# Two chained scans in a four-block network: convolution banks, norms in halves, two chunk ends on another engine, output in three pieces

## What was changed

- The second scan's convolutions use banks 0 to 3 in turn; its `dt` uses bank 7, and its other small products have fixed banks. The fill of the first scan's rounds is laid out anew: tails of phase 7 stand earlier, partly ahead of the rounds, the norm of phase 9 and its convolutions come earlier, and so do the steps of the logarithm.
- In the first scan `z`, `G` and the last unit stand ahead of the cumulative sums; copying x to token rows (`rows`) and the own-term coefficients (`coef`) are steps of their own, behind the transposes and the masks.
- The normalisation of phases 9 and 10 is done in two halves of two tiles, with other VectorE steps between.
- The ends of chunks 0 and 1 (`yg`) run on GpSimd, those of chunks 2 and 3 stay on VectorE.
- An end of a feed-forward phase issues its first tail in two parts, so that only the last of its products waits for the last unit.
- The output is stored in three pieces: tiles 0 to 3, 4 and 5, 6 and 7.

```diff
     def end(p):
-        return tail(p) + [("resid", p)]
+        n = TILES_OF.get(PHASES[p][0])
+        return (tail(p, 0, 0, n - 1) + tail(p, 0, n - 1, n) + tail(p, 1) if n else tail(p)) + [("resid", p)]
...
-            steps += {8: [("yg", b, 0), ("own", b, 2), ("own", b, 3)], 9: [("yg", b, 1)]}.get(r, [])
+            steps += {8: [("own", b, 2), ("own", b, 3)], 9: [("yg", b, 0)], 10: [("yg", b, 1)]}.get(r, [])
...
-    out += [("dt", 0)] + conv(0, 0) + conv(0, 1) + taps(0, 0) + log(0, 0) + conv(0, 2) + taps(0, 1) + log(0, 1) + units(7, 4, 5)
+    out += [("dt", 0)] + conv(0, 0) + conv(0, 1) + log(0, 0) + taps(0, 0) + log(0, 1) + conv(0, 2) + taps(0, 1) + units(7, 4, 5)
...
-    out += each("cum", 0, CUMS) + [("G", 0), ("xt", 0, 0), ("xt", 0, 1)] + units(7, 7) + [("xt", 0, 2), ("xt", 0, 3), ("z", 0, 2), ("z", 0, 3)]
-    out += tail(7, 0, 0, 4)
+    out += [("z", 0, 2), ("z", 0, 3), ("G", 0)] + units(7, 7) + each("cum", 0, CUMS)
+    for t in range(T):
+        out += [("xt", 0, t), ("rows", 0, t)]
+    out += [("coef", 0)] + tail(7, 0) + tail(7, 1, 0, 2)
     out += rounds(0, {
-        (0, 0): tail(7, 0, 4, 6), (0, 2): tail(7, 0, 6, 8), (1, 0): tail(7, 1, 0, 2), (1, 1): tail(7, 1, 2, 4),
-        (2, 0): tail(7, 1, 4, 6), (2, 1): tail(7, 1, 6, 8), (3, 0): [("resid", 7)], (3, 1): [("stats", 9)],
-        (4, 1): [("rstd", 9)], (5, 0): [("xhat", 9)], (6, 0): [("front", 9)], (6, 1): [("dt", 1)],
-        (7, 3): conv(1, 0), (7, 2): conv(1, 1), (7, 0): taps(1, 0, 1, 2), (7, 1): taps(1, 0, 3) + conv(1, 2),
-        (8, 0): taps(1, 1, 1, 2), (8, 1): taps(1, 1, 3) + silu(1, 0) + conv(1, 3), (9, 0): taps(1, 2, 1, 2), (9, 1): taps(1, 2, 3) + silu(1, 1) + conv(1, 4),
-        (10, 0): log(1, 0), (10, 1): taps(1, 3, 1, 2), (11, 0): log(1, 1) + taps(1, 3, 3) + silu(1, 2) + conv(1, 5), (11, 1): taps(1, 4, 1, 2),
-        (12, 0): log(1, 2) + taps(1, 4, 3) + silu(1, 3), (12, 1): log(1, 3) + taps(1, 5, 1), (13, 0): taps(1, 5, 2, 3), (13, 1): silu(1, 4, 5),
+        (0, 0): tail(7, 1, 2, 4), (0, 2): tail(7, 1, 4, 6), (1, 0): tail(7, 1, 6, 8), (1, 1): [("resid", 7)], (2, 0): [("stats", 9)],
+        (4, 0): [("xhat", 9, 0)], (4, 1): [("rstd", 9), ("xhat", 9, 1)], (5, 0): [("front", 9)], (5, 1): [("dt", 1)],
+        (6, 0): conv(1, 0), (6, 1): conv(1, 1) + log(1, 0), (7, 3): conv(1, 2), (7, 2): conv(1, 3), (7, 1): taps(1, 0, 1, 2),
+        (8, 0): taps(1, 0, 3) + log(1, 1), (8, 1): taps(1, 1, 1) + silu(1, 0), (9, 0): taps(1, 1, 2, 3) + conv(1, 4), (9, 1): log(1, 2) + silu(1, 1),
+        (10, 0): taps(1, 2, 1, 2) + conv(1, 5), (10, 1): taps(1, 2, 3) + log(1, 3), (11, 0): taps(1, 3, 1, 2) + silu(1, 2), (11, 1): taps(1, 3, 3) + taps(1, 4, 1),
+        (12, 0): taps(1, 4, 2, 3) + silu(1, 3), (12, 1): taps(1, 5, 1), (13, 0): taps(1, 5, 2, 3), (13, 1): silu(1, 4, 5),
     })
-    out += each("cum", 1, CUMS) + [("yg", 0, 2), ("yg", 0, 3), ("G", 1), ("xt", 1, 0), ("xt", 1, 1)] + each("yT", 0, T) + [("xt", 1, 2), ("xt", 1, 3)]
+    out += each("cum", 1, CUMS) + [("xt", 1, 0), ("xt", 1, 1), ("G", 1), ("yg", 0, 2), ("yg", 0, 3), ("xt", 1, 2), ("xt", 1, 3)]
+    out += each("yT", 0, T) + each("rows", 1, T) + [("coef", 1)]
...
-            use(2 + (at[1] % 2 if kind == "conv" else 1), kind, *at)
+            use(at[1] % 4 if kind == "conv" else 7, kind, *at)
+        elif kind == "cum" and at[0]:
+            use(4 + at[1] % 4, kind, *at)
+        elif kind == "xt" and at[0]:
+            use(at[1], kind, *at)
...
-            for p in (last - 1, last):
-                for j in range(2):
+            outs = out.rearrange("(t p) d -> p t d", p=P)
+            for p, tiles in ((last - 1, ((1, 0, 4),)), (last, ((0, 4, 6), (1, 6, 8)))):
+                for j, lo, hi in tiles:
+                    if p < last:
+                        copied(sp, "tail", p, 0)
                     copied(sp, "tail", p, j)
-            sp.dma_start(out.rearrange("(t p) d -> p t d", p=P), X[:, :, :]).then_inc(out_done, 16)
-            sp.wait_ge(out_done, 16)
+                    sp.dma_start(outs[:, lo:hi, :], X[:, lo:hi, :]).then_inc(out_done, 16)
+            sp.wait_ge(out_done, 48)
...
+        def wait_yg(eng, b, t):
+
+            if t < 2:
+                eng.wait_ge(yg_pool_ready, 2 * b + t + 1)
+            else:
+                eng.wait_ge(yg_ready, 2 * b + t - 1)
...
+                elif kind == "yg" and at[1] < 2:
+
+                    b, t = at
+                    copied(pool, "lev", b, t, 0)
+                    copied(pool, "z", b, T - 1)
+                    pool.wait_ge(own_ready, T * b + t + 1)
+                    link(nc.gpsimd.tensor_tensor(Y[b][t], Y[b][t], XTOK[:, t, :], ALU.add))
+                    nc.gpsimd.tensor_tensor(XTOK[:, t, :], Y[b][t], ZS[:, t, :], ALU.mult).then_inc(yg_pool_ready, 1)
...
-                for t in range(T):
+                for t in range(T) if half is None else (2 * half, 2 * half + 1):
                     nc.vector.tensor_scalar(XH[:, t, :], X[:, b * T + t, :], MV[:, t, 0:1], RSTD[:, t:t + 1],
                                             ALU.subtract, ALU.mult).then_inc(xhat_ready, 1)
...
-                    copied(dve, "G", b)
-                    nc.vector.scalar_tensor_tensor(COEF[:, t * NH:(t + 1) * NH], v3[:, t, :], GCC[:, t:t + 1], SKIP[:, :],
-                                                   ALU.mult, ALU.add)
...
+                elif kind == "coef":
+
+                    copied(dve, "G", at[0])
+                    for t in range(T):
+                        ins = nc.vector.scalar_tensor_tensor(COEF[:, t * NH:(t + 1) * NH], v3[:, t, :], GCC[:, t:t + 1], SKIP[:, :],
+                                                             ALU.mult, ALU.add)
+                    ins.then_inc(coef_ready, 1)
```

More of the change, by code:

```diff
@@ L190, in schedule @@
+    out += each("yT", 0, T) + each("rows", 1, T) + [("coef", 1)]
     out += rounds(1, {
-        (0, 0): tail(8, 0, 0, 2), (0, 2): tail(8, 0, 2, 4), (0, 1): [("rr", 0)], (1, 0): tail(8, 1, 0, 2), (1, 1): tail(8, 1, 2, 4),
-        (2, 0): [("z", 1, 0), ("resid", 8)], (2, 1): [("z", 1, 1), ("stats", 10)], (3, 0): [("z", 1, 2)], (3, 1): [("rstd", 10), ("z", 1, 3)],
-        (4, 1): [("xhat", 10)], (5, 1): [("front", 10)], (6, 1): units(10, 0, 1), (7, 2): units(10, 1, 2),
+        (0, 0): tail(8, 0, 0, 2), (0, 2): tail(8, 0, 2, 4), (0, 1): [("rr", 0)], (1, 0): tail(8, 1, 0, 2), (1, 1): tail(8, 1, 2, 4) + [("resid", 8)],
+        (2, 0): [("z", 1, 0)], (2, 1): [("z", 1, 1), ("stats", 10)], (3, 0): [("z", 1, 2)], (3, 1): [("z", 1, 3)],
+        (4, 0): [("xhat", 10, 0)], (4, 1): [("rstd", 10), ("xhat", 10, 1)], (5, 1): [("front", 10)], (6, 1): units(10, 0, 1), (7, 2): units(10, 1, 2),
@@ L197, in schedule @@
     out += [("resid", 9), ("stats", 11)] + tail(10, 0) + [("xhat", 11)] + tail(10, 1, 0, 4) + [("front", 11)] + tail(10, 1, 4, 8)
-    out += units(11, 0, 1) + [("resid", 10)] + units(11, 1) + end(11)
+    out += [("resid", 10)] + units(11) + end(11)
     own_place = [step[1] for step in out if step[0] == "rstd"]
@@ L317, in psum_uses @@
                 use(6 + k, "oT", at[0], k)
+        elif kind == "G" and at[0]:
+            use(5, "G", 1)
+            use(6, "BT", 1)
         elif kind == "G":
@@ L325, in psum_uses @@
         elif kind in ("conv", "dt") and at[0]:
-            use(2 + (at[1] % 2 if kind == "conv" else 1), kind, *at)
+            use(at[1] % 4 if kind == "conv" else 7, kind, *at)
[3 more added lines that the diff above has]
+            use(at[1], kind, *at)
+        elif kind == "yT" and not at[0]:
+            use((7, 4, 5, 6)[at[1]], kind, *at)
         elif kind == "z" and at[0]:
@@ L562, in program @@
         own_ready = sem("own_ready")
+        coef_ready = sem("coef_ready")
+        yg_pool_ready = sem("yg_pool_ready")
         w_ready = sem("w_ready")
@@ L760, in own_term @@
                 copied(pool, "xt", b, t)
+                pool.wait_ge(coef_ready, b + 1)
                 xt = XTOK[:, t, :].rearrange("p (h c) -> p h c", c=HP)
@@ L1014, in _ @@
                     nc.scalar.activation(BT[at[0]], src[:, :], ACT.Copy).then_inc(emptied("BT", *at), 1)
-                elif kind == "xt":
+                elif kind == "rows":
                     b, t = at
@@ L1043, in _ @@
                     b, t = at
-                    act.wait_ge(yg_ready, T * b + t + 1)
+                    wait_yg(act, b, t)
                     if b or t:
@@ L1116, in stats, with xhat @@
                 nc.vector.tensor_scalar(VEPS[:, :], MV[:, :, 1], EPS, None, ALU.add).then_inc(var_ready, 1)
-            def xhat(p):
+            def xhat(p, half=None):
                 b = PHASES[p][1]
@@ L1347, in step_on @@
                     table_in(dve, b, "all")
+                    if t >= 2:
+                        wait_yg(dve, b, t - 2)
                     nc.vector.tensor_tensor(heads(Y[b][t % 2]), heads(src[:, :]), spread(FQ, LEVELS, t), ALU.mult).then_inc(freed, 1)
@@ L1354, in finish @@
```

(10 more changed lines are left out.)

## The computation

```
x = x + 0.5 * ffn0(norm(x))      # F0: gate/up/down, weights looked up in a table of 16
x = x + attn(norm(x))            # A: top and bottom 32 keys of 128 heads
x = x + 0.5 * ffn0(norm(x))      # F0
x = x + 0.5 * ffn1(norm(x))      # F1: Hadamard-folded weights, inner width 1024
x = x + scan(norm(x))            # M
x = x + 0.5 * ffn1(norm(x))      # F1

def scan(u):
    z, xBC, dt_raw = split(u @ in_proj.T)              # 512, 768, 64 columns
    xBC = silu(causal_conv4(xBC) + conv_b)             # 6 tiles of 128 channels, 4 taps
    x, B, C = split(xBC)                               # 512, 128, 128
    dt = softplus(dt_raw + dt_bias); dA = dt * -exp(A_log)
    # 64 heads of 8: h[t] = h[t-1]*exp(dA[t]) + B[t] (dt*x)[t];  y[t] = C[t] h[t]
    y = (y + x * D) * silu(z)
    return (y * rsqrt(mean(y*y) + eps) * norm_w) @ out_proj.T
```

## Where the time went without the edit

| what | value |
|---|---|
| median of 3 runs | 692.47 us (690.76 to 699.13) |
| the profiled execution | 696.07 us, its span 694.3 us, mean granted clock 0.916 |
| TensorE matmuls busy | 592.9 us, 85% of the span |
| VectorE / ScalarE / GpSimd busy | 387.1 / 217.6 / 176.4 us |
| chain that ended last | TensorE 58%, VectorE 21%, issue 8%, ScalarE 6%, GpSimd 4%, DMA 1% |
| one level's multiply on VectorE (L1345) | 698 ns, x54 |
| one weighting on GpSimd (L755) | 1103 ns, x54 |
| DMA | mean 20 GB/s |

### Its profile

The page is one execution under the profiler, slowest core; times in us unless marked ns, Lnnn a source line. Parts: engine busy times, 40 slices in busy tenths (PEclk is TensorE's granted clock), DMA queues, the critical chain, the costliest instruction groups (busy, mean ns, idle before and its releaser), DMA issues.

```text
span 694.3 us, 7044 instructions
## 1 busy us (share of the span) xinstructions
PE 592.9 (85%) x2500; PEld 376.0 (54%) x2500; DVE 387.1 (56%) x711; ACT 217.6 (31%) x375; POOL 176.4 (25%) x169
## 2 busy tenths in 40 slices
PE   1968989898889869999999998987648797999996
PEld 1423366453345545777778756643214554668775
DVE  6899964986493442344531673366467556753220
ACT  0411102726456556203450455102213611111110
POOL 0000003403152303318240082553210545311000
PEclk9989979959879978999999998999768998999999
DMA  8401000000000000001100000000000000000001
GB/s 331 158 0 69 1 0 1 16 1 16 1 17 15 2 0 1 1 0 30 50 1 1 0 1 0 0 1 0 0 1 0 0 2 0 0 1 1 1 0 60
DMA packets 7074, 13.57 MB, mean 20 GB/s; under 512 B 2000, under 2 KB 5120, under 8 KB 6400
## 3 DMA queue, kind: packets, MB, share of 16 engines
q1 hardware_dynamic: 4448, 7.83, 3.4%
q10 hardware_dynamic: 2592, 5.30, 2.1%
HBM read 11.03 MB, written 1.05 MB: 17 GB/s over the span
## 4 chain that ended last, share of the span: by engine, by line
PE 58%; DVE 21%; issue 8%; ACT 6%; POOL 4%; DMA 1%; SPq 0%; DVEq 0%; POOLq 0%; ACTq 0%
PE bank L1610 16%; PE bank L1521 16%; PE bank L1727 5%; PE bank L1477 3%; PE bank L1535 3%; DVE U L1087 3%; PE bank L1668 3%; DVE U L1412 2%; DVE U L1094 2%; PE bank L1466 2%; DVE U L1082 2%; DVE XH L1127 1%; PE bank L1686 1%; PE bank L1568 1%; DVE HT L1273 1%
## 5 line engine op out<-in xcount | busy, mean ns | idle before, releaser
L755 POOL TENSOR_TENSOR U<-HT,U 128x512 f32<-128x512 f32 x54 | 58.4, 1103 | 111.4 <-PE bank L1727 62.1
L1345 DVE TENSOR_TENSOR bank<-bank,U 128x512 f32<-128x512 f32 x54 | 37.5, 698 | 49.9 <-PE bank L1727 42.1
L768 POOL TENSOR_TENSOR RSTD<-VEPS,NHALF 128x4 f32<-128x4 f32 x12 | 12.2, 1016 | 192.0 <-DVE VEPS L1116 192.0
L1521 PE MATMUL bank<-XTH,WUGH 128*128 128x512 f32 x128 | 57.7, 451 | 1.5 <-DVE X L1170 1.5
L1610 PE MATMUL bank<-WDN,HT 128*128 128x256 f32 x256 | 57.1, 379 | 1.1 <-DVE HT L1277 1.1
L1727 PE MATMUL bank<-U 128*128 128x512 f32 x96 | 50.8, 639 | 5.7 <-POOL U L755 3.0
L1610 PEld LDWEIGHTS bank<-WDN,HT 128*128 128x128 f32 x256 | 48.5, 190 | 11.1 <-issue 4.9
L1277 DVE SCALAR_TENSOR_TENSOR HT<-bank,WSUG,SG 128x512 f32<-128x512 f32 x32 | 23.9, 750 | 53.5 <-PE bank L1521 37.8
L1521 PE MATMUL bank<-XT,WGHOST 128*128 128x512 f32 (+1 forms) x96 | 44.4, 613 | 10.8 <-DVE WGHOST L1099 9.3
L1610 PE MATMUL bank<-WGHOST,HT 128*128 128x256 f32 (+1 forms) x192 | 50.0, 417 | 4.1 <-DVE HT L1273 2.1
L1521 PE MATMUL bank<-XTL,WUGH 128*128 128x512 f32 x128 | 50.7, 396 | 0.0
(11 more groups left out here) (205 smaller groups left out, 1100.8 us busy)
## 6 DMA issues: line engine op xcount, KB each, us to landing
U<-in_w_ug ACTq DMA_DIRECT2D x2, 1024.0 KB, 11.3
U<-in_w_in SPq DMA_DIRECT2D x1, 1344.0 KB, 5.6
U<-in_gu_idx SPq DMA_DIRECT2D x1, 1120.0 KB, 7.5
X<-in_x SPq DMA_DIRECT2D x2, 512.0 KB, 10.3
WDN<-in_w_dn ACTq DMA_DIRECT2D x2, 512.0 KB, 13.4
U<-in_w_qkv SPq DMA_DIRECT2D x1, 1024.0 KB, 4.7
U<-HT SPq DMA_DIRECT2D x16, 64.0 KB, 2.0
out_dram<-X SPq DMA_DIRECT2D x1, 1024.0 KB, 4.5
```

The costliest lines, as they stand in the source:

```text
L755: nc.gpsimd.tensor_tensor(W[n % WBUFS].rearrange("p (h c) -> p h c", c=HP), xd, ft.unsqueeze(2).to_broadcast([P, NH, HP]), ALU.mult).then_ ...
L1345: nc.vector.tensor_tensor(heads(src[:, :]), heads(src[:, :]), spread(FQ, lv - 1, t), ALU.mult).then_inc(freed, 1)
L1521: ins = nc.tensor.matmul(dst[0:rows, :], w, xt, start=(t == 0), stop=(t == len(terms) - 1))
```

## Expected

Around the second scan's convolutions TensorE and VectorE wait for each other; with four banks VectorE sets the pace. Terms 17 + 3.5 + 2 + 2 + 2 = 26.5 us off 692.5 give 666 us; predicted 667, range 656 to 680.

## On the chip

The kernel now needs 4.3% less time.

The changed kernel took 664.6 us (median of 4 runs, 662.85 to 673.95) against 693.8 us (4 runs, 690.76 to 699.13): a ratio of 0.9565, 95% interval 0.9501 to 0.9629. The forecast was 667 us, with a range of 656 to 680.

What follows compares the result with a forecast made beforehand.

Steps and rivals of the forecast that it cites:

- The main cause: Second scan's convolutions: TensorE and VectorE wait for each other over banks, 19.3 us in four pieces; four banks hardly wait.
- Convolutions, forecast 17 us: Second scan's convolutions, 480 to 540 us: with four banks VectorE's own work sets the pace, 17 us gained.
- the first scan's rounds, forecast nothing: Earlier statistics remove GpSimd's 3.0 us hold in round 4, but rounds 2 to 5 lose TensorE filling: counted 0.
- Two chunk ends to GpSimd, 2.8 us off VectorE: Convolutions' stretch: VectorE's 35.25 us of work falls by about 2.8 us for two chunk ends moved to GpSimd.
- The logarithm, forecast 3.5 us: GpSimd's logarithm chain holds the masks' matmuls 3.9 us; projections, G and a unit ahead of it gain 3.5 us.
- The second scan and the hand-over, forecast 2 us: The other scan's rounds and the hand-over between scans: 2 us gained.
- The end, forecast 4 us with two ends of earlier phases in it: First tail spared its 1.14 us wait, here and at two other ends: 2 us; smaller last store piece: 2 us.
- The way to no gain: Rounds 2 to 6 stretch 8 us, convolution rounds gain only 6, the rest 6: about 688 us; within 2%, chance 0.12.

## Review

### Why the prediction was right, and in which terms it was not

The measured gain was 29.2 us, 26.5 us were forecast. The direction, the main cause and the sum were right; some terms of the sum were mis-sized, and one step on the way, that work moved to GpSimd makes VectorE's share shorter by as much, did not hold.

**The main cause.** The second scan's convolutions shared two PSUM banks, and a convolution in TensorE's order waited for VectorE's taps of the one two before it, while the levels that VectorE needed next stood behind that convolution. Giving the convolutions four banks instead of two, and nothing else, brought the kernel before from 695.7 to 676.9 us; taking the banks and the early places away from the changed kernel brought it from 664.6 to 679.8 us. TensorE's wait there was 19.3 us with two banks and 16.4 us when they were put back, and was absent with four. By the medians this is half to two thirds of the gain (15.2 to 18.7 of 29.2 us). Part of it came by way of the clock: with four banks alone the same matmuls of the convolutions' stretch took 31.8 us instead of 36.7, at a granted clock of 0.86 instead of 0.78.

**Convolutions, forecast 17 us, and the first scan's rounds, forecast nothing: 18.0 us together.** From the first scan's first state product to the second cumulative sums the kernel took 93.0 us before and 75.0 us after, 18.0 us less, and 74.0 us with four banks alone. The part ahead of the second dt product fell from 34.4 to 30.5 us and the part behind it from 58.6 to 44.6 us, but this split misleads: the changed list has the dt product a round earlier, so a round's two level products count in the second part. Beside the banks the new list shows no further gain in this trace. It is of the kernel's longest execution, in which the clock fell to 0.70 from 460 to 480 us and the dt product took 3.52 us; in the three kernels that have the same list up to there it took 1.97 us, and two of them needed 70.7 us (chunk ends back on VectorE) and 71.9 us (late logarithm) instead of 75.0. What the list adds in the kernel's other executions stays open.

**Two chunk ends to GpSimd, 2.8 us off VectorE: the move was real, the saving was not.** VectorE's busy time between the second dt product and the second cumulative sums rose from 32.7 to 35.1 us. The chunk ends' 2.8 us did leave, and two level multiplies of 0.70 us came in with the round that changed sides. The rest is seven steps of the logarithm: the changed list puts them where GpSimd is working on its chunk ends and weightings, and they took 7.0 us instead of 3.1, a median of 1178 ns instead of 425. These 3.9 us are more than the 2.8 us saved. Four of them, 4.82 us, stand ahead of one level's multiply, and TensorE waited 3.3 us in one piece for it. With these steps late all were back at 424 ns, and with the chunk ends on VectorE the median was 425 ns. Neither made the kernel measurably faster: 665.6 us in a single run and 669.2 us (663.7 to 675.5) against 664.6. With late steps the stretch was 2.0 us shorter, but the next one 1.8 us longer. The late place has its own wait: a level's multiply stands behind the logarithm's other steps and two taps there, and TensorE waited 5.2 us for it.

This is what slows two engines side by side in the Trainium skill, "SBUF — State Buffer", section "SBUF: two separate sides": a VectorE instruction with two inputs in SBUF takes the port pair that GpSimd reads through, and whichever comes second waits for the other's whole instruction. The traces agree: the logarithm's steps have both inputs in SBUF and stretch to 1178 ns, while the taps, which read a PSUM bank and one SBUF tile, stay at some 0.75 us beside the same GpSimd work.

**The logarithm, forecast 3.5 us: 1.7 us came of it.** TensorE's 3.9 us wait for the logarithm is gone, but the stretch from the first dt product to the first state product fell only from 48.5 to 46.8 us, because three more pieces of a tail, 24 matmuls, stand in it. At 1.73 us for a piece of eight they are 5.2 us, which the forecast left out. Without them the stretch became some 6.9 us shorter, about twice the forecast; the granted clock there rose from 0.93 to 1.00. The 5.2 us have left the rounds behind it and are part of their 18.0 us. From the first dt product to the second cumulative sums it is 19.7 us against 3.5 + 0 + 17 = 20.5 us forecast. In the rounds TensorE now waits 3.6 us behind a state update that stands after the statistics on VectorE, and 3.3 us instead of 1.9 for the normalisation. With the whole first half laid out as before, the changed kernel took 670.75 us, 6.2 us more, with overlapping intervals.

**The second scan and the hand-over, forecast 2 us.** 16.3 to 16.5 us and 74.3 to 72.0 us: 2.1 us, as forecast.

**The end, forecast 4 us with two ends of earlier phases in it.** The last stretch fell from 71.3 to 65.8 us, 5.5 us. The store's last piece saved 4.9 - 2.5 = 2.4 us. Two waits of TensorE are gone, 1.1 us for the last unit and 1.5 us for a residual that had stood between two units of the last phase; the second was in nobody's sum. What the two earlier ends brought can't be read: seven kernels reached the first dt product between 388.3 and 395.8 us, and the five that have the new ends lie on both sides of the two that have not.

**The way to no gain**, in which the thinned rounds grow by 8 us at a fallen clock, levels stay serial and the kernel takes 688 us, did not come about. The clock did fall in the thinned rounds of the traced execution, to 0.70 from 460 to 480 us, but with their tails gone they did not grow, and together with the convolutions' stretch they became 18.0 us shorter, as the bank wait was gone entirely.

In all the kernel became 303.4 - 276.0 = 27.4 us shorter from the first dt product on, by a trace of its longest execution, against 26.5 forecast. That the two meet so closely is in part luck: in the first stretch the tail work left out and the gain taken too low nearly cancelled, the 2.8 us of the chunk ends came back as 3.9 us of longer steps, and the residual's 1.5 us had not been counted.

### What to carry to other kernels

When engines walk one static list, price a wait by what stands behind it in the queue, not by its own operation: one line that gave a producer four buffers instead of two was worth 18.7 us by the medians, more than all the rearranging around it. Then work out whose busy time becomes the limit, and put nothing in that stretch that makes this engine's work longer, such as SBUF-only steps beside a busy GpSimd, nor long steps right ahead of the one that the other engine waits for. And when a step at which you cut two traces has itself moved in the list, compare across it and not up to it.

### What the runs showed of the hardware that was not expected

A VectorE step on two SBUF tiles of 128x256 took 425 ns alone and 1178 ns in the median, up to 1370 ns, beside a busy GpSimd. GpSimd pays a little as well: its chunk-end operations took 1.26 to 1.27 us where no such step stood beside them, and 1.44 and 1.32 us here. They stand side by side in the changed kernel, first GpSimd and then VectorE:

```profile
495.02 1.44 POOL L830 TENSOR_TENSOR U<-U 128x512 f32<-128x512 f32 x1
496.54 1.32 POOL L831 TENSOR_TENSOR U<-U 128x512 f32<-128x512 f32 x1
```

```profile
492.67 0.74 DVE L1446 SCALAR_TENSOR_TENSOR U<-bank,CW,U 128x509 f32<-128x509 f32 x1
493.33 4.82 DVE L1346 SCALAR_TENSOR_TENSOR U<-U 128x256 f32<-128x256 f32 x4
498.18 0.70 DVE L1378 TENSOR_TENSOR bank<-bank,U 128x512 f32<-128x512 f32 x1
498.79 0.74 DVE L1446 SCALAR_TENSOR_TENSOR U<-bank,CW,U 128x511 f32<-128x511 f32 x1
```

Four linked steps take 4.82 us where the same four took 1.79 us in the kernel before, with GpSimd idle, and the instructions around them that read a bank keep their 0.70 and 0.74 us.

Fewer waits of TensorE went with a higher granted clock: with the bank waits gone and not one matmul changed, the matmuls of the convolutions' stretch took 31.8 us instead of 36.7, at 0.86 instead of 0.78.
